# Attention output turned in 32x32 blocks by VectorE ahead of one padded projection, with the engines' orders per group rewritten

**Trace summary.** How to read it: one execution, slowest core, us unless ns; L and a number is a source line. 1 busy time by engine, 2 the same in 40 slices (tenths; PEclk the granted TensorE clock), 3 DMA queues, 4 the chain that set the end, 5 groups by cost and what they waited for, 6 DMA issues and landing times.

```text
span 1023.3 us, 29807 instructions
## 1 busy us (share of the span) xinstructions
PE 975.8 (95%) x10792; PEld 634.0 (62%) x10792; DVE 676.4 (66%) x1617; ACT 487.4 (48%) x1004; POOL 249.6 (24%) x343
## 2 busy tenths in 40 slices
PE   5777999999999999999999999999999999999998
PEld 2454666656666665666666566666656666665655
DVE  6666667666766766676676667667666766666641
ACT  2554445454544545454454545445454544544431
POOL 3324040321304032130403213040321304031000
PEclk9797999999999999999999999999999999999999
DMA  8321212112121211213121121212112130101001
GB/s 227 94 79 50 75 32 63 52 48 86 38 90 40 60 51 48 86 38 90 40 60 51 48 86 38 90 40 60 51 48 86 38 97 16 47 12 32 15 13 36
DMA packets 73227, 60.20 MB, mean 59 GB/s; under 512 B 13600, under 2 KB 73184, under 8 KB 73184
## 3 DMA queue, kind: packets, MB, share of 16 engines
q1 hardware_dynamic: 70784, 58.14, 19.9%
q10 hardware_dynamic: 2400, 1.49, 0.6%
HBM read 33.63 MB, written 6.49 MB: 39 GB/s over the span
## 4 chain that ended last, share of the span: by engine, by line
issue 63%; POOL 17%; PE 14%; DVE 3%; ACT 1%; POOLq 1%; DMA 0%; ACTq 0%; DVEq 0%
PE pF L622 6%; POOL turned L1635 6%; POOL roped L1639 4%; POOL h_bias L1613 4%; POOL rs L1607 2%; POOL rs L1602 1%; PE pF L606 1%; PE pF L659 1%; PE pM L408 1%; DVE mx L1340 1%; PE pO L606 1%; PE pF L635 1%; PE pM L606 1%; PE pM L422 1%; PE pA L535 1%
## 5 line engine op out<-in xcount | busy, mean ns | idle before, releaser
L622 PE MATMUL pF<-a0h,w 128*128 128x396 f16 x1024 | 339.5, 332 | 0.0
L622 PE MATMUL pF<-a0l,w 128*128 128x396 f16 x1024 | 337.2, 329 | 0.0
L622 PEld LDWEIGHTS pF<-a0h,w 128*128 128x128 f16 x1024 | 99.2, 97 | 78.0 <-issue 16.9
L622 PEld LDWEIGHTS pF<-a0l,w 128*128 128x128 f16 x1024 | 99.8, 97 | 52.5
L1607 POOL TENSOR_TENSOR rs<-ve,half 99x1 f32<-99x1 f32 x64 | 35.2, 550 | 374.6 <-DVE ve L1380 374.6
L1007 ACT ACTIVATE ET<-pA,back 99x792 f32<-99x792 f32 x128 | 111.1, 918 | 32.1 <-PE pA L538 32.1
L1039 ACT ACTIVATE a1h<-pF 128x396 f16<-128x396 f32 x128 | 63.6, 497 | 120.6 <-PE pF L622 120.6
L1396 DVE SCALAR_TENSOR_TENSOR a1l<-pF,a1h 128x396 f16<-128x396 f32 x128 | 72.5, 566 | 65.5 <-ACT a1h L1039 65.4
L1340 DVE TENSOR_REDUCE mx<-pA 99x16 f32<-99x1584 f32 x64 | 115.0, 1797 | 0.5 <-PE pA L515 0.4
L1602 POOL TENSOR_TENSOR rs<-ve,half 128x1 f32<-128x1 f32 x64 | 35.4, 553 | 267.5 <-DVE ve L1242 267.5
L1635 POOL TENSOR_TENSOR turned<-turned,sinT 128x396 f32<-128x396 f32 x64 | 61.6, 962 | 84.3 <-DVE turned L1323 84.3
(11 more groups left out here) (199 smaller groups left out, 2076.5 us busy)
## 6 DMA issues: line engine op xcount, KB each, us to landing
X<-in_x_dram SPq DMA_DIRECT2D x128, 128.0 KB, 2.2
X<-in_x_dram SPq DMA_DIRECT2D x64, 112.0 KB, 2.0
h_prev<-h SPq DMA_DIRECT2D x64, 99.0 KB
out_dram<-ob SPq DMA_DIRECT2D x64, 99.0 KB
X<-in_x_dram SPq DMA_DIRECT2D x64, 96.0 KB, 2.1
h_tok<-h_blk SPq DMA_DIRECT2D x192, 25.0 KB
qMl<-ql SPq DMA_DIRECT2D x128, 24.8 KB, 1.9
qMh<-qh SPq DMA_DIRECT2D x124, 24.8 KB, 1.9
```

Of the source, the lines that this page charges most:

```text
L622: mm = pe.matmul(pF[m % 2][:, 0:N], w1[:, c, m * 128:(m + 1) * 128], part[:, c, :], start=(c == 0 and part is a0h), stop=(c == C1 - 1 and ...
```

**Starting point.**

| what | us |
|---|---|
| time, median of 3 runs (1025.79 to 1027.38) | 1025.84 |
| the profiled execution's own time | 1025.18 |
| its span in the profile | 1023.3 |
| TensorE (PE) matmuls busy | 975.8 (95%) |
| VectorE (DVE) busy | 676.4 (66%) |
| ScalarE (ACT) busy | 487.4 (48%) |
| GpSimd (POOL) busy | 249.6 (24%) |

**Task.**

```
h = tok(x)                               # 64 x 99 x 256
y = layernorm(h)
q, k, v = rope(y @ Wq.T), rope(y @ Wk.T), y @ Wv.T    # 16 heads of 16
att = softmax(q k^T / sqrt(16))
h = h + (att @ v) @ Wu.T + bu
z = layernorm(h)
z = relu(s0 * concat(z, -z) @ (+-1: 512 x 1024)) * 2
z = relu(s1 * z @ (+-1: 1024 x 1024)) * 2
h = h + s2 * z @ (+-1: 1024 x 256)
```

**Modification.** Per sequence: ScalarE's copy of pO to oU, TensorE's four transposes of oU and its two of o are gone. VectorE turns all of pO in 32x32 blocks into oB (`cut_o`). There, on each of 128 partitions (a head in its group of four and a token within 32) lie 16 blocks of 32: 16 values and the sum. It divides them (`norm_o`; the rows of tokens past 99 get a large denominator through a max). ScalarE rounds o to float16 into the first 16 columns of each block of oP, VectorE writes the rest of the subtraction into the other 16 and turns oP in 32x32 blocks into oS. There each head has 32 rows, 16 of the high part and 16 of the low part. `project` multiplies oS by the high and by the low part of a weight whose rows stand twice for each head, in eight matmuls in place of six. The weight's new layout is made once, by GpSimd copies and eight transposes. The bank pO is now given back by `cut_o` on VectorE.

The order of the instructions is written out anew on each engine for groups 2 to 14 (`steady`), the latter part of group 1 (`second`) and group 15 (`last`).

```diff
-        oU = sb("oU", [128, NQ, T])
-        o = sb("o", [128, D])
-        oh = sb("oh", [128, DC, T], F16)
-        ol = sb("ol", [128, DC, T], F16)
+        oB = sb("oB", [128, NQ * BQ, SQ])
+        o = sb("o", [128, NQ * BQ, HD])
+        oP = sb("oP", [128, NQ * BQ, SQ], F16)
+        oS = sb("oS", [128, NQ, BQ * SQ], F16)
...
         # TensorE, attend
-                        mm = pe.matmul(pO[32 * j:32 * j + 32, q * T:(q + 1) * T], V[0:T, s, q * QH + j, :],
+                        mm = pe.matmul(pO[32 * j:32 * j + 32, BQ * SQ * q:BQ * SQ * q + T], V[0:T, s, q * QH + j, :],
...
-            def o_back(n):
-
-                pe.wait_ge(oU_copied, n + 1)
+            def project(n):
+
+                pe.wait_ge(o_laid, n + 1)
                 for q in range(NQ):
-                    mm = pe.transpose(pM[0:T, q * 128:(q + 1) * 128], oU[:, q, :], ident[:, :])
-                mm.then_inc(oU_turned, 1)
-
-            def o_turn(n):
-                pe.wait_ge(o_done, n + 1)
-                to_T(pM, o, T).then_inc(oT_done, 1)
-
-            def project(n):
-                pe.wait_ge(o_low, n + 1)
-                three_terms(pM[0:T, 0:D], lambda x, c: o_parts[x][:, c, :],
-                            lambda y, c: wT_parts[y][:, 3, c, :]).then_inc(wu_done, 1)
+                    for part in (wuh, wul):
+                        mm = pe.matmul(pM[0:T, 0:D], oS[:, q, 0:T], part[:, q, :],
+                                       start=(q == 0 and part is wuh), stop=(q == NQ - 1 and part is wul))
+                mm.then_inc(wu_done, 1)
...
         # ScalarE
-            def oU_copy(n, again):
-                act.wait_ge(av_done, n + 1)
-                if again:
-                    act.wait_ge(oU_turned, n)
-                nc.scalar.copy(oU[:, :, :], pO[:, 0:NQ * T].rearrange("p (q t) -> p q t", q=NQ)).then_inc(oU_copied, 1)
...
-            def oT_copy(n, again):
-                act.wait_ge(oT_done, n + 1)
+            def o_round(n, again):
+                act.wait_ge(o_done, n + 1)
                 if again:
-                    act.wait_ge(wu_done, n)
-                nc.scalar.copy(oh[:, :, :], pM[:, 0:DC * T].rearrange("p (c t) -> p c t", c=DC)).then_inc(oT_copied, 1)
+                    act.wait_ge(o_laid, n)
+                nc.scalar.copy(oP[:, :, 0:HD], o[:, :, :]).then_inc(o_high, 1)
...
         # VectorE
-            def o_lower(n):
-                dve.wait_ge(oT_copied, n + 1)
-                nc.vector.tensor_tensor(ol[:, :, :], pM[:, 0:DC * T].rearrange("p (c t) -> p c t", c=DC),
-                                        oh[:, :, :], ALU.subtract).then_inc(o_low, 1)
+            def o_lower(n, again):
+
+                dve.wait_ge(o_high, n + 1)
+                nc.vector.tensor_tensor(oP[:, :, HD:SQ], o[:, :, :], oP[:, :, 0:HD], ALU.subtract).then_inc(o_low, 1)
+                dve.wait_ge(o_low, n + 1)
+                if again:
+                    dve.wait_ge(wu_done, n)
+                nc.vector.transpose(oS[:, :, :].rearrange("p q t -> p (q t)"),
+                                    oP[:, :, :].rearrange("p b r -> p (b r)")).then_inc(o_laid, 1)
...
-            def norm_o(n, again):
-                ov = pM[0:T, :].rearrange("p (h d) -> p h d", h=HEADS)
-                dve.wait_ge(oU_turned, n + 1)
+            def cut_o(n, again):
+
+
+                dve.wait_ge(av_done, n + 1)
                 if again:
                     dve.wait_ge(o_done, n)
-                nc.vector.reciprocal(rden[0:T, :], ov[:, :, HD]).then_inc(rden_done, 1)
+                nc.vector.transpose(oB[:, :, :].rearrange("p b r -> p (b r)"), pO[:, :]).then_inc(o_cut, 1)
+
+            def norm_o(n, again):
+                dve.wait_ge(o_cut, n + 1)
+                nc.vector.tensor_tensor(den[:, :], oB[:, :, HD], past[:, :], ALU.max).then_inc(den_done, 1)
+                dve.wait_ge(den_done, n + 1)
+                nc.vector.reciprocal(rden[:, :], den[:, :]).then_inc(rden_done, 1)
                 dve.wait_ge(rden_done, n + 1)
                 if again:
-                    dve.wait_ge(oT_done, n)
-                nc.vector.tensor_tensor(o[0:T, :].rearrange("p (h d) -> p h d", h=HEADS), ov[:, :, 0:HD],
-                                        rden[0:T, :].unsqueeze(2).to_broadcast([T, HEADS, HD]),
+                    dve.wait_ge(o_low, n)
+                nc.vector.tensor_tensor(o[:, :, :], oB[:, :, 0:HD],
+                                        rden[:, :].unsqueeze(2).to_broadcast([128, NQ * BQ, HD]),
                                         ALU.mult).then_inc(o_done, 1)
...
         # TensorE, one sequence of the loop body written out anew
+            def steady(g, ahead):
...
+                attend(g, 0, True, ahead, True)
+                scores(g, 1)
+                layer1(f, 1, 6, 8)
+                layer1(f, 2, 0, 2)
+                pe.wait_ge(o_cut, n + 1)
+                y1_turn(n + GB + 2)
+                z_turn(f - 1, 1)
+                layer1(f, 2, 2, 4)
+                layer1(f, 2, 4, 6)
+                max_turn(n + 1)
+                layer1(f, 2, 6, 8)
+                pe.wait_ge(y1_low, n + GB + 3)
+                values(n + GB, 0, pO)
+                scores_T(g, 1)
+                pe.wait_ge(v_copied, n + GB + 1)
+                dwt(g + 1, 3)
+                layer1(f, 3, 0, 2)
+                pe.wait_ge(fin_done, 2 * f)
+                project(n)
```

More of the change, by code:

```diff
@@ L68 @@
 NQ = HEADS // QH
+SQ = 32
+BQ = 128 // SQ
 RT = 4
@@ L247, in wait_apart, with groups @@
             eng.wait_ge(semaphore, count)
-        def groups(eng, front0, group):
+        def groups(eng, front0, group, steady, last):
             front0()
@@ L851, in first_heads @@
                     y2_turn(n - 1)
+                if isinstance(g, int) and g == 1:
+                    second()
+                    return
                 for s in range(GB):
@@ new lines, in second @@
+            def second():
+                g, n, f, ahead = 1, GB, 0, True
+                max_turn(n)
+                layer1(f, 0, 0, 2)
+                layer1(f, 0, 2, 4)
+                layer1(f, 0, 4, 6)
+                pe.wait_ge(lo0, C1 * f + 6)
+                y1_turn(n + GB + 1)
+                layer1(f, 0, 6, 8)
+                layer1(f, 1, 0, 2)
+                scores_T(g, 0)
+                pe.wait_ge(y1_low, n + GB + 2)
+                dwt(g + 1, 2)
+                layer1(f, 1, 2, 4)
+                layer1(f, 1, 4, 6)
+                attend(g, 0, True, ahead, True)
+                scores(g, 1)
+                layer1(f, 1, 6, 8)
+                layer1(f, 2, 0, 2)
+                pe.wait_ge(o_cut, n + 1)
+                y1_turn(n + GB + 2)
+                layer1(f, 2, 2, 4)
+                layer1(f, 2, 4, 6)
+                max_turn(n + 1)
+                layer1(f, 2, 6, 8)
+                pe.wait_ge(y1_low, n + GB + 3)
+                values(n + GB, 0, pO)
+                scores_T(g, 1)
+                pe.wait_ge(v_copied, n + GB + 1)
+                dwt(g + 1, 3)
+                layer1(f, 3, 0, 2)
+                project(n)
+                layer1(f, 3, 2, 4)
+                layer1(f, 3, 4, 6)
+                layer1(f, 3, 6, 8)
+                attend(g, 1, True, ahead, True)
+                scores(g, 2)
+                layer1(f, 4, 0, 2)
+                layer1(f, 4, 2, 4)
+                pe.wait_ge(o_cut, n + 2)
+                y1_turn(n + GB + 3)
+                pe.wait_ge(h2_done, n + 1)
+                y2_turn(n)
+                layer1(f, 4, 4, 6)
+                layer1(f, 4, 6, 8)
+                pe.wait_ge(y1_low, n + GB + 4)
+                values(n + GB + 1, 1, pO)
+                max_turn(n + 2)
+                layer1(f, 5, 0, 2)
+                layer1(f, 5, 2, 4)
+                scores_T(g, 2)
+                pe.wait_ge(y2_lo, n + 1)
+                project(n + 1)
+                layer1(f, 5, 4, 6)
+                layer1(f, 5, 6, 8)
+                attend(g, 2, True, ahead, True)
+                scores(g, 3)
+                layer1(f, 6, 0, 2)
+                layer1(f, 6, 2, 4)
+                qk(g + 1, 2, pF[1])
+                qk(g + 1, 3, pO)
+                max_turn(n + 3)
+                layer1(f, 6, 4, 6)
+                layer1(f, 6, 6, 8)
+                layer1(f, 7, 0, 2, True)
+                layer1(f, 7, 2, 4)
+                pe.wait_ge(h2_done, n + 2)
+                y2_turn(n + 1)
+                scores_T(g, 3)
+                qk(g + 1, 0, pO)
+                pe.wait_ge(y2_lo, n + 2)
+                project(n + 2)
+                pe.wait_ge(turn_done, 4 * g + 7)
+                values(n + GB + 2, 2, pO)
+                qk(g + 1, 1, pF[0])
+                attend(g, 3, True, ahead, True)
+                layer1(f, 7, 4, 6)
+                if ahead:
+                    pe.wait_ge(turn_done, 4 * g + 8)
+                    dwt(g + 2, 0, pF[0])
+                pe.wait_ge(h2_done, n + 3)
+                y2_turn(n + 2)
@@ L871, in _ @@
```

(97 more changed lines are left out.)

633 lines of the change are left out of this document (556 added, 77 removed).

**After the run.** New time over old: 0.9947, so faster.

| | before | after |
|---|---|---|
| time, median (range), us | 1026.61 (1025.79 to 1029.81) | 1021.35 (1020.98 to 1022.63) |
| span in the profile, us | 1023.3 | 1019.2 |
| TensorE matmuls busy, us | 975.8 | 948.6 |
| VectorE busy, us | 676.4 | 760.9 |
| ScalarE busy, us | 487.4 | 463.9 |

The ratio is 0.9947, 95% interval 0.9933 to 0.9961: faster by half a per cent, where 999 us was forecast.

What follows compares the result with a forecast made beforehand. The prediction took TensorE to bound the kernel where the change acts. It summed 1025.8 - 31 (TensorE's saving) + 5 - 1 (longer waits and setup against recovered idle time) to about 999 us, between 983 and 1019 us.

Steps and rivals of the forecast that it cites:

- That TensorE bounds the kernel: Between 120 and 940 us TensorE is busy 811.5 of 820 us, so whatever leaves its stream shortens the span.
- The saving on TensorE, 31 us: Per sequence, six transposes leave and two matmuls join: net 0.39 us, 25 us over 64, plus 5 to 8 us of gaps.
- The size of VectorE's additions, 1.6 us per sequence: Float32 turn, float16 turn and max on VectorE: 0.75, 0.6 and 0.25 us per sequence, 102 us over the kernel.
- The share of VectorE, 82% of the steady part: VectorE's busy share of the steady part was to rise from 68% to some 82%.
- the setup, 1 us: The added setup was to cost about 1 us.
- It fits ... I allow 4 us: VectorE's added work fits; TensorE's waits grow 4 us as bank pO comes free through VectorE's ordered queue.
- path to a slower kernel: VectorE's queue late each sequence: TensorE stands 0.9 us at pO's free or the laid-out operand, 58 us, 1053 us; slower 0.11.
- The rewritten orders may recover a part of the 8.5 us: The new instruction orders may win back part of the 8.5 us that TensorE idles in the 820 us stretch.

**Why the prediction was wrong.**

The change was forecast at 999 us (983 to 1019), about 27 us faster; it measured 1021.35 us against 1026.61 us, 0.5% faster. The direction held, the size did not. A change of less than 2% had been given a chance of 0.03, although the range itself reached up to 1019 us, 0.7% below the kernel before.

**The main cause.** The saving on TensorE came, some 31 us, and waits of TensorE took most of it back. The work that the change puts on VectorE (two block turns and a max, 1.6 us per sequence) stands in VectorE's ordered queue just ahead of results that TensorE takes almost as soon as they are there: in one sequence of the kernel before, the divided output was ready 0.33 us before TensorE took it. The kernel before with only these operations added, on data that nobody reads, took 1065.4 us, 38.7 us more: TensorE waited 23.9 us in 57 waits for the divided output, which it had waited for once before. The changed kernel with the general orders in place of those written out took 1073.8 us, 47 us more than the kernel before. The rewritten orders win 52 us back, and a gain of 5 us is left. What is left of waits in the changed kernel has two parts. Group 0, where TensorE has no feed-forward work to do meanwhile, takes 6.0 us longer, since TensorE waits longer ahead of each of its four projections, 9.2 in place of 2.4 us. And each later group has 1.20 us more of stalls. Of these the turns' length explains 0.40 us (the stall ahead of the projection fell from 0.58 to 0.18 us when the turns were cut to a quarter). The stalls at the rotation of q and k, 0.48, 0.48 and 0.40 us, did not change by it and belong to the new order.

The kernel before with only TensorE's share of the change (six transposes out, two matmuls more) took 1021.9 us: TensorE's stream became 1.47 us shorter per group of four sequences, and stalls took 1.35 us of that, up to 0.6 us of it by this kernel's own doing, since two VectorE operations lasted longer in it. So even without the added work most of the saving did not come through in the old order.

**That TensorE bounds the kernel** (811 of 820 us busy at full clock): true, but only half of it. Putting six transposes back in the changed kernel cost 28.5 us, so TensorE's time counts. But a busy share of 99% for one engine and 68% for another says nothing of the second's slack: with the turns made twice the changed kernel took 52.6 us more. The Trainium skill, page "Perfetto Trace Analysis", section "Identifying the Most-Contended Engine", says that TensorE's matmul busy share is not a good measure of how close a kernel is to the roofline, because pipelined instructions look smaller in the trace. The trace agrees that the share misleads, though here the other way round, as a matmul of 396 columns is shown for 0.33 us and takes 0.17 us of the stream: TensorE is shown idle for 2.8% of the steady stretch of the changed kernel (busy 796.6 of 820 us), while by the distances between starts it stands 2.15 of 59 us in each group, 3.6%.

**The saving on TensorE, 31 us** (0.61 us of transposes per sequence, less 0.22 us for two more matmuls, and 5 to 8 us of small gaps): right, as far as the split into stream and stalls goes. Between the two kernels the stream of a group of four became 1.93 us shorter, 0.48 us per sequence, 31 us over 64. The transposes and matmuls make 25 us of this, so some 6 us are the small gaps.

**The size of VectorE's additions, 1.6 us per sequence**: right, 0.71, 0.71 and 0.18 us. The Trainium skill, page "Vector Engine (DVE) Microarchitecture Reference", section "3.8 The reshape front-end and per-opcode configuration", states that the block transpose sustains one element per cycle and lane. The rows bear out a cost by elements and not by bytes: 512 columns take 705 ns in float32 and 711 ns in float16, 128 columns 304 and 311 ns, which is 1.04 ns for each further column in both. I had put the float16 turn lower. The division of the softmax grew too, from 424 to 513 ns, which the sum did not have.

**The share of VectorE, 82% of the steady part, and the setup, 1 us**: both high. Only some 55 of the 64 sequences fall into the 820 us that the share was taken of, which makes 79% of the same figures; it measured 78%. The first scores start 0.9 us earlier than before, so no cost of the setup is seen up to there.

**"It fits ... I allow 4 us" for waits**: this is the step that failed. By the figures here the waits took some 23 us: the stalls grew by 1.20 us per group, some 17 us over the 14 groups of full work if all did as the one measured, and group 0 by 6.0 us until the first feed-forward matmul (95.0 to 101.0 us). The place was wrong too. The 4 us were put where the bank pO comes free through VectorE, and for that TensorE waits only 2.4 us in two waits in the changed kernel, but 16.0 us in 19 waits for the laid-out operand of the projection, 9.2 us of it in group 0; that wait stood only in the path to a slower kernel. And that a busy share below 100% leaves room is what the added load by itself refutes: with VectorE busy 72% of the span, the kernel took 38.7 us more.

**"The rewritten orders may recover a part of the 8.5 us"**: far too small, since I measured their worth against the kernel before and not against the new data path. Without them the changed kernel takes 1073.8 us. The path to a slower kernel that the prediction named, VectorE's queue late for each sequence and 1053 us, is what the general orders show, and worse. I gave it the right mechanism and did not ask what in the change stood against it: the diff places each turn, each rotation and each low part by hand among TensorE's pieces.

**What stays open.** The written-out orders were not run with the old data path, so how much of their 52 us the kernel before could have had is not known. Nor is it known whether TensorE's share alone would have gained more in a new order. The loss in group 0 follows the waits ahead of its projections, 6.8 us more of them, less the 0.9 us by which it starts sooner; the mean granted clock up to its end is 0.87 before and 0.88 after, so the clock does not explain it. The turns' length is a small part of it, as with the turns cut to a quarter it got 1.2 us shorter; which of the other operations and steps between the engines make the rest was not isolated. In three other kernels group 0 was also run at a lower clock: with TensorE's share alone (2.3 us longer than before, mean clock 0.81), with six transposes put back (2.9 us longer than the changed kernel, 0.80) and with the turns made twice (7.2 us longer, 0.83). There clock and waits were not told apart. That an earlier place for the rotation of q and k would take out the three stalls there was not tried.

**What to carry to other kernels.**

Where one engine is busy 99% and another 68% of the time, moving work from the first to the second is worth what it saves only where the second's ordered queue has room ahead of each result that the first waits for. Its busy share does not tell. Look at each result that the first engine takes: how long it lies ready before it is taken, and whether the second came to it straight from its queue or had itself stood idle for the first just before. In the first case less work on the second helps, in the second only another order does. Two cheap kernels price such a move before it is built: the old kernel with only the added load (here 38.7 us more), and the old kernel with only the saving (here 4.7 us less), where the operations that stay should read from the same memory as before. And such a move and a new order of the instructions belong together: here the move alone took 47 us more.

**What the runs showed of the hardware.**

The view's idle time of TensorE understates a wait by the overlap of two matmuls: 0.32 us shown where the starts stand 0.65 us apart and 0.17 us would do.

VectorE's 32x32 turn of 512 columns takes 705 ns from float32 in PSUM, 703 ns from float32 in SBUF (in the kernel with the added load alone) and 711 ns on float16 in SBUF; half the bytes, and a source in SBUF, bring nothing. Cut to 128 columns the two turns take 304 and 311 ns.

A VectorE operation that reads two tensors from SBUF can take twice as long while GpSimd works on a large tensor. The changed kernel's division (128x256, both operands in SBUF) takes 425 ns on average in the 49 executions that no GpSimd operation on 256 columns or more overlaps, and 815 ns in the 14 that lie within one to nine tenths or more. The old division, with one operand in PSUM, takes 424 ns in both cases, and so does the one of the kernel with TensorE's share alone as long as nothing overlaps it (425 ns; up to 992 ns otherwise).

TensorE's granted clock differs between kernels, and between executions of one, at much the same work. Four executions of the kernel with TensorE's share alone had means of 0.979 to 0.985. From 40 to 50 us TensorE is busy for 6.97 us before and 7.04 us with six transposes out of each sequence, at a granted clock of 0.53 and 0.51; from 50 to 60 us it is then at 0.96 and at 0.50, which is 1.2 GHz. In the changed kernel with the general orders, waits of 1.16 and 0.74 us close together were followed by 3 us at 0.50 in some groups and not in others, 1.6 us a time.
